# GpSimd instead of SyncE issues three of nine row transfers of slot 3 in a fused two-block kernel

### What does this kernel compute?

```python
x = _layernorm(x + _L0_attn_ref(...))   # 8 heads of 128, 2 latent KV heads, causal softmax, T = 1024
x = _layernorm(x + _L0_ffn_ref(...))    # int8-quantised product with one 128x128 matrix
x = _layernorm(x + _L1_attn_ref(...))   # 16 heads of 8, rotary positions, causal softmax
x = _layernorm(x + _L1_ffn_ref(...))    # 128 -> 512 -> 128, ternary weights, exact gelu
# x: (4, 1024, 128) float32

# the second attention:
Q = _rope(Q, freqs)
K = _rope(K, freqs)
scores = jnp.einsum('bhqd,bhkd->bhqk', Q, K) / sqrt(d)
scores = jnp.where(causal, -jnp.inf, scores)
probs = jax.nn.softmax(scores, axis=-1)
heads = jnp.einsum('bhqk,bhkd->bhqd', probs, V)
```

### What was edited?

For slot 3 alone, the step QC leaves SyncE's list and enters GpSimd's list right behind the step ("part", "own", 3), the addition into `xo` at line 1337. GpSimd waits until both transfers of the first piece have landed in DRAM and issues the same three transfers (128 rows of 512 bytes of keys, and twice 64 rows of 256 bytes of queries). They count on a semaphore of their own, `first_in`, and TensorE waits for 6 x 16 on the old one and 3 x 16 on the new. All else keeps its place in each list.

```diff
@@ -188,6 +188,7 @@
 LANDED = {"Q": 1500, "X": 1300, "KA": 1430, "KB": 1430, "KW": 2600, "QC": 2300, "QA": 3200, "QS": 2800, "W": 1500, "rope": 1500, "b2": 1500}
 ISSUE = {"Q": 1900, "KA": 1050, "KB": 950, "KW": 480, "QC": 1450, "QA": 1750, "QS": 1450, "out": 380, "W": 1300, "rope": 1300, "b2": 1500}
 WARM_UP = 12
+ELSEWHERE = {("QC", PAIRS - 1): "pool"}
 
 
 
@@ -604,6 +605,9 @@
 
 HOLDS = 200000
 ORDER = engine_orders()
+for moved, to in ELSEWHERE.items():
+    ORDER["sp"].remove(("move", *moved))
+    ORDER[to].insert(ORDER[to].index(("part", "own", PAIRS - 1)) + 1, ("move", *moved))
 ROUND = {x[1:]: n for n, x in enumerate(x for x in ORDER["pe"] if x[0] == "round")}
 NORM_OF = {"norm1": "Y", "norm2": "FF", "norm3": "Z", "norm4": "O"}
 STATS = {LATE[x[1]] if x[0] == "late" else x[1:]: n for n, x in enumerate(
@@ -750,6 +754,7 @@
         qt_in = [[sem(f"qt_in{g}{j}") for j in range(REP)] for g in range(KV0)]
         kq_out = [[sem(f"kq_out{k}{s}") for s in range(PAIRS)] for k in range(PIECES)]
         qk_in = [sem(f"qk_in{s}") for s in range(PAIRS)]
+        first_in = sem("first_in")
         rope_done, rot_done = sem("rope_done"), sem("rot_done")
         piece1, rest1, piece2, piece3 = sem("piece1"), sem("rest1"), sem("piece2"), sem("piece3")
         xo_done, half_done = sem("xo_done"), sem("half_done")
@@ -815,6 +820,17 @@
                 engine.tensor_tensor(kq3[:, s % 2, 2, :], kq_rest[:, :], kq3[:, s % 2, 1, :], ALU.subtract).then_inc(piece3, 1)
 
         block = ctx.enter_context(nc.Block())
+
+        def fetch(queue, s, landed, k_src, k_at, q_src, q_at):
+
+            queue.dma_start(KF[k_at:k_at + UNIT_HEAD_ROWS, s], k_src.rearrange("(v r) n -> r v n", v=VUNITS)).then_inc(landed, 16)
+            for j in range(HEADS_A_UNIT):
+                own_d = q_src.rearrange("(v j r) n -> j r v n", v=VUNITS, j=HEADS_A_UNIT)[j]
+                queue.dma_start(QZ[q_at + HD1 * j:q_at + HD1 * j + HD1, s, :, j, :], own_d).then_inc(landed, 16)
+
+        def fetch_first(queue, s):
+
+            fetch(queue, s, first_in if ("QC", s) in ELSEWHERE else qk_in[s], keys1_d[s][:, 0:PAIR], Q_LAST, own1_d[s][:, 0:P], K_LAST)
 
         @block.sync
         def _(sp):
@@ -871,18 +887,14 @@
                         rows = slice(HD1 * JOINT * j, HD1 * JOINT * (j + 1))
                         own_d = own1_d[arg].rearrange("(v j r) (b n) -> j (r b) v n", v=VUNITS, j=HEADS_A_UNIT, b=JOINT)[j]
                         sp.dma_start(QZ[rows, arg, :, j, :], own_d).then_inc(qk_in[arg], 16)
-                elif name in ("QC", "QS"):
-                    if name == "QC":
-                        sp.wait_ge(kq_out[0][arg], 32)
-                        (k_src, k_at), (q_src, q_at) = (keys1_d[arg][:, 0:PAIR], Q_LAST), (own1_d[arg][:, 0:P], K_LAST)
-                    else:
-                        sp.wait_ge(kq_out[2][arg], 16)
-                        (k_src, k_at), (q_src, q_at) = (last1_d[arg][:, 0:PAIR], K_LAST), (last1_d[arg][:, PAIR:], Q_LAST)
+                elif name == "QC":
+                    sp.wait_ge(kq_out[0][arg], 32)
                     sp.wait_ge(const_done, 2)
-                    sp.dma_start(KF[k_at:k_at + UNIT_HEAD_ROWS, arg], k_src.rearrange("(v r) n -> r v n", v=VUNITS)).then_inc(qk_in[arg], 16)
-                    for j in range(HEADS_A_UNIT):
-                        own_d = q_src.rearrange("(v j r) n -> j r v n", v=VUNITS, j=HEADS_A_UNIT)[j]
-                        sp.dma_start(QZ[q_at + HD1 * j:q_at + HD1 * j + HD1, arg, :, j, :], own_d).then_inc(qk_in[arg], 16)
+                    fetch_first(sp, arg)
+                elif name == "QS":
+                    sp.wait_ge(kq_out[2][arg], 16)
+                    sp.wait_ge(const_done, 2)
+                    fetch(sp, arg, qk_in[arg], last1_d[arg][:, 0:PAIR], K_LAST, last1_d[arg][:, PAIR:], Q_LAST)
                 elif name == "W":
                     of = slice(late + FF * arg, late + FF * arg + FF)
                     sp.dma_start(packB[:, of], packB_d[:, of]).then_inc(in_W, 16)
@@ -1094,7 +1106,10 @@
                         q, k = QT(slice(0, M_ROWS[0]), c, g)[:, j, P * t:P * t + P], KT[0:M_ROWS[0], g, k0:k0 + wide]
                     else:
                         if u == 0 and j == 0 and k0 == 0:
-                            pe.wait_ge(qk_in[c], 16 * 9)
+                            apart = ("QC", c) in ELSEWHERE
+                            pe.wait_ge(qk_in[c], 16 * (6 if apart else 9))
+                            if apart:
+                                pe.wait_ge(first_in, 16 * 3)
                             pe.wait_ge(in_rows, 32)
                         rows, v = slice(0, M_ROWS[1]), HEADS_A_UNIT * u + j // HEADS_A_UNIT
                         q, k = QZ[rows, c, v, j % HEADS_A_UNIT, :], keys1(rows, v, k0, wide)
@@ -1324,6 +1339,9 @@
                     pool.wait_ge(stats_ready, k + 1)
                     then(pool.tensor_scalar(var[:, k, 0:tiles], mv[:, k, 0:tiles, 1], EPS, None, ALU.add))
                     pool.tensor_tensor(rstd[:, k, 0:tiles], var[:, k, 0:tiles], minus_half[:, 0:tiles], ALU.pow).then_inc(rstd_ready, 1)
+                elif kind == "move":
+                    pool.wait_ge(kq_out[0][a[1]], 32)
+                    fetch_first(pool, a[1])
                 elif kind == "part" and a[0] == "scale":
 
                     G = a[1]
```

### What does the profiler show before the change?

The page is one execution under the profiler, slowest core; times in us unless marked ns, Lnnn a source line. Parts: engine busy times, 40 slices in busy tenths (PEclk is TensorE's granted clock), DMA queues, the critical chain, the costliest instruction groups (busy, mean ns, idle before and its releaser), DMA issues.

```text
span 215.9 us, 6765 instructions; the slowest of 8 cores (213.8 to 215.9 us)
## 1 busy us (share of the span) xinstructions
PE 195.9 (91%) x2525; PEld 122.4 (57%) x2525; DVE 169.1 (78%) x574; ACT 127.5 (59%) x262; POOL 81.9 (38%) x136
## 2 busy tenths in 40 slices
PE   7987999999999997999998999989876999999782
PEld 2564557665655764676574446556544656766371
DVE  0489998999979999988977899999730999941572
ACT  2233374647673576557466468565577668799720
POOL 8810031532798945534643044314331110022061
PEclk9999999999999999999999999999999999999998
DMA  5980003334910000241251330000044000000001
GB/s 147 256 122 12 6 17 95 86 77 132 197 11 2 0 5 2 58 118 28 77 123 49 92 77 5 1 5 3 2 112 93 6 1 5 7 1 3 3 12 36
DMA packets 17519, 11.24 MB, mean 52 GB/s; under 512 B 7109, under 2 KB 16069, under 8 KB 17477
## 3 DMA queue, kind: packets, MB, share of 16 engines
q1 hardware_dynamic: 17424, 10.64, 20.6%
q0 software_dynamic: 64, 0.18, 0.6%
HBM read 6.90 MB, written 2.23 MB: 42 GB/s over the span
## 4 chain that ended last, share of the span: by engine, by line
PE 55%; DVE 18%; issue 10%; ACT 7%; SPq 5%; DMA 3%; POOL 0%; DVEq 0%; POOLq 0%; ACTq 0%
PE ps_acc L1037 11%; PE ps_s L1045 8%; PE ps_st L1122 5%; DVE scratch L1598 5%; PE ps_acc L1030 5%; ACT probs L1161 4%; PE ps_st L1048 4%; PE ps_s L1048 3%; PE ps_st L1054 2%; SPq L853 2%; DMA QZ<-mrow_b 2%; PE ps_st L1045 2%; DVE mx L1601 1%; PE ps_s L1080 1%; PE ps_pt L913 1%
## 5 line engine op out<-in xcount | busy, mean ns | idle before, releaser
L1161 ACT ACTIVATE probs<-ps_st 128x512 f32<-128x512 f32 x152 | 84.7, 595 | 35.1 <-PE ps_st L1122 19.1
L1598 DVE CUSTOM_DVE_ANT_0 scratch<-ps_s,causal 128x256 bf16<-128x256 f32 (+3 forms) x128 | 63.3, 516 | 6.5 <-PE ps_s L1045 4.6
L1305 POOL TENSOR_SCALAR_AFFINE_SELECT probs<-probs 128x512 f32<-128x512 f32 (+1 forms) x40 | 21.7, 548 | 74.1 <-ACT probs L1161 73.7
L1601 DVE TENSOR_REDUCE mx<-ps_s 128x1 f32<-128x512 f32 x64 | 43.7, 682 | 7.3 <-PE ps_s L1048 7.2
L1045 PE MATMUL ps_s<-KT,queries 96*128 96x512 f32 (+2 forms) x96 | 32.9, 406 | 1.5 <-DVE mx L1601 1.1
L1122 PE MATMUL ps_st<-queries,KT 98*128 98x512 f32 x72 | 27.6, 435 | 0.0
L1030 PE MATMUL ps_acc<-probs,V 128*9 128x128 f32 x576 | 22.2, 273 | 2.5 <-ACT probs L1161 2.3
L1045 PEld LDWEIGHTS ps_s<-KT,queries 96*128 96x128 f32 x96 | 16.7, 189 | 10.5 <-DVE mx L1598 3.9
L1037 PE MATMUL ps_acc<-probs,V 128*32 128x256 f32 (+1 forms) x320 | 22.1, 366 | 0.2 <-issue 0.2
L1048 PE MATMUL ps_st<-QZ,KF 103*32 103x256 bf16 x448 | 20.5, 273 | 1.3 <-ACT probs L1161 0.5
L1037 PE MATMUL ps_acc<-probs,ones 128*32 128x256 f32 (+1 forms) x320 | 21.4, 358 | 0.0
(11 more groups left out here) (168 smaller groups left out, 301.6 us busy)
## 6 DMA issues: line engine op xcount, KB each, us to landing
queries<-QHL SPq DMA_DIRECT2D x24, 64.0 KB, 2.1
rope<-rope_in SPq DMA_DIRECT2D x4, 256.0 KB, 6.6
keys<-kq SPq DMA_DIRECT2D x8, 128.0 KB, 2.0
KF<-keys SPq DMA_DIRECT2D x4, 256.0 KB
packB<-packB_in SPq DMA_DIRECT2D x1, 963.0 KB, 7.7
xT<-xT_in SPq DMA_DIRECT2D x2, 256.0 KB, 5.4
xr<-xr_in SPq DMA_DIRECT2D x1, 512.0 KB, 13.8
packB<-packB_in SPq DMA_DIRECT2D x2, 256.0 KB, 3.1
```

The source lines that it names most:

```text
L1161: act.activation(probs[:, e % PROBS_RING, :], ps_st[e % ST_RING][:, :], ACT.Exp, scale=SCALE[GROUPS[E_STEPS[e][0]][0]]).then_inc(st_free, 1)
L1305: return pool.affine_select(out=view, in_=view, compare_op=ALU.is_ge, fill=0.0, base=0, pattern=[[0, heads], [1, P]], channel_multiplier=-1)
L1598: dve.tensor_tensor_reduce(out=scratch[:, m % 2, 0:w], in0=src, in1=(causal0, causal1)[l][:, 512 - w:512], scale=1.0, scalar=LOWEST, op0=A ...
L1601: dve.reduce_max(dst, src, axis=AX.X).then_inc(s_free, 1)
```

### How fast was the old version?

| | us |
|---|---|
| median of 3 runs | 217.75 (217.32 to 219.81) |
| the profiled execution, its own time | 217.77 |
| its span, slowest core (all: 213.8 to 215.9) | 215.9 |
| busy PE, DVE, ACT, POOL | 195.9, 169.1, 127.5, 81.9 |
| transfer of a piece to DRAM (`keys<-kq`), issue to landing, median | 2.0 |
| idle VectorE ahead of the first maximum of slot 3 | 7.20 |

### What did the forecast say?

Nine transfers on SyncE were taken to end the stretch before slot 3's maxima; GpSimd's delay was expected to outweigh the SyncE gain. The sum was 217.75 + 1.1 = 218.9 us, range 217.1 to 221.0.

### Faster or slower?

Change in run time: +1.5%.

The changed kernel took 220.97 us (median of 4 runs, 220.32 to 223.11), the kernel before 217.53 us (216.99 to 219.81). The ratio is 1.0146, with a 95% interval of 1.010 to 1.0192, so it is slower. The profiled execution took 221.39 us with a span of 219.5 us on its slowest core, core 7.

A forecast was written before the change was run, and what follows sets the result against it.

The forecast's parts named there:

- a slow landing of GpSimd's own transfers: Risk named against the forecast: the transfers GpSimd issues land slowly, giving 220 us or more; no chance of its own.
- Slower by over 1%: Outcome class for the whole kernel's time, chance 0.28, beside 0.68 for within 1% and 0.04 for faster by over 1%.
- SyncE is freed of 1.48 us: The issues from 159.04 to 160.52 us leave SyncE, which was held to end this stretch with nine transfers.
- its later issues move up by only 0.2 to 0.8 us: SyncE's next step reads the second piece, whose write should land at 159.7 to 160.3 us, limiting the gain.
- GpSimd's issues take 2.3 to 3.5 us: Three issues ahead of the variance step: 2.3 us at 0.76 us each, estimated up to 3.5 for more, shorter rows.
- GpSimd's steps move by 2 to 3 us: Standard deviation, norm, TensorE's XT3 and the mask before the products all come about 2 to 3 us later.
- TensorE comes to slot 3's maxima 0.5 to 1.7 us later: At slot 3's first maxima: TensorE comes 1.5 to 2.7 us later, less the 1.00 us it stood still anyway.
- The slack of about half a microsecond ahead of XT3: TensorE takes its steps in order, with about half a us of slack around XT3 and the mask.
- The 1.00 us for which TensorE stands still before the maxima: TensorE's wait until slot 3's last rows land: up to 1.00 us to win, or to absorb part of the delay.
- The delay reaches the end: Behind 167 us TensorE is nearly always busy, so the later start of the maxima should reach the kernel's end.
- The sum of 218.9 us: Forecast time of the whole kernel: 217.75 us plus 1.1 us of delay.

### Why the prediction gave the right direction and too small a time

The main cause is a chain of three links. GpSimd, given three issues of 1.84 us in all, starts its own next steps 1.57 us later. TensorE, which takes its steps in order, pauses for 0.94 us ahead of the XT3 round and for 0.60 us for the mask. After the first of these pauses its clock falls from 2.4 to 1.2 GHz on some cores. With GpSimd merely held for 2.1 us by fills and every transfer left on SyncE, the kernel took 1.0122 of the time before, against 1.0143 for the change on the same chip. With the change and the first pause filled by four idle products, the clock stayed up and the kernel took 1.003.

The measured 220.97 us lies just inside the end of the forecast range, 221.0, and that is luck. The reason given for 220 us or more was a slow landing of GpSimd's own transfers; they landed more than 2 us before they were needed, and the clock, which took the time there, was not in the forecast. Slower by over 1%, as it came out, had been given a chance of 0.28.

The forecast, point by point (`krot` is the sum that ends the rotation of slot 3's keys and queries, the last common point ahead of the moved issues):

- **SyncE is freed of 1.48 us, but its later issues move up by only 0.2 to 0.8 us, because the next one waits for the second piece's write.** Right. The next issue started 6.02 us after `krot` before (core 5) and 5.26 us after it in the change, 0.76 us sooner. The Trainium skill, page "DMA: Bandwidth & Descriptors", section "Issuing engines are not separate DMA queues", says that issuing from several engines at once only saves the issuing sequencer's time; the trace agrees, for those 0.76 us are all that was had, and with the issues put behind the mask they brought no measurable gain (1.0011).
- **GpSimd's issues take 2.3 to 3.5 us.** Too much: 0.66 us for the keys and 0.59 us for each query transfer, 1.84 us. More and shorter rows did not make them dearer than the 0.76 us of the one issue the estimate rested on. SyncE's took 0.37 and 0.48 us.
- **GpSimd's steps move by 2 to 3 us, and TensorE comes to slot 3's maxima 0.5 to 1.7 us later.** The mechanism was right and the first size too large (1.57 us). The working has a slip: 2 to 3 us less half a microsecond of slack is 1.5 to 2.5, not 2.7, and less the 1.00 us it is 0.5 to 1.5. On the cores that kept their clock, XT3 came 1.0 us later and the first maximum at 13.1 to 13.2 us after `krot`, against 12.0 to 13.1, mean 12.4: 0.8 us on the mean. The slack of about half a microsecond ahead of XT3 was there, 1.57 less 1.0 us.
- **The 1.00 us for which TensorE stands still before the maxima absorbs a part.** True of the core shown, not of the chip. Before the change, the wait for the last rows was 1.00 and 1.06 us on two cores, 0.3 to 0.4 us on two more and nothing on the other four.
- **The delay reaches the end.** Right: from the first maximum to the end every core took 48.3 to 48.4 us, before and after. In a second profiled execution of the change one core took 49.2 us.
- **The sum of 218.9 us.** Low by 2 us, because a term is missing: the clock. The forecast priced TensorE's pause as the time of the pause. The records show that behind it 16 products took 1.04 us, not 0.62, while the half clock lasted (3.4 or 6.8 us), which put the first maximum at 14.2 to 15.1 us on four of the eight cores, 1 to 2 us on top of the delay.

What this does to the chip's time is seen in the spans of cores over all compared executions (33 before, 9 changed), sorted by the mean granted clock of the core. Before, 259 of 264 had a clock over 0.99 and spanned 214.8 us on the mean. In the changed kernel 27 of 72 were over 0.99 and spanned 216.1 us, and 45 were at 0.99 or under and spanned 217.8 us. So the delay is worth about 1.2 us on the mean core and the fall about 1.8 us more where it comes. The time is that of the slowest core, and in all nine executions that was one at 0.99 or under. With the pause filled, none of 72 was at 0.99 or under, and they spanned 215.9 us. The slowest core of an execution spanned 215.9 us on the mean before, 216.9 with the pause filled and 219.1 in the change, so there the delay is worth 1.0 us and the fall 2.2 us. (In the time itself the kernel with the pause filled isn't clear of the one before: 1.003, 0.9999 to 1.006.)

The Trainium skill, page "TensorE: Matmul & The Clock Gate", section "What's actually happening", says that the clock has two levels, 1.2 and 2.4 GHz, chosen by how busy the array was lately. The windows agree: 0.50 or 1.00, and values between only where a window holds the change of level.

What stays open is why, of cores with the same pauses to within 0.1 us, some fall and some do not, and why a fall lasts 3.4 us on some and 6.8 us on others. The kernel with GpSimd held for only 1.45 us, with pauses of 0.29 and 0.60 us, showed no fall there in its profiled execution, but 7 of its 72 cores had a mean clock of 0.99 or under. And with GpSimd held for 2.1 us, one core's clock fell before the hold began, which no run here explains.

### What carries over to other kernels?

An issue costs the engine that makes it, and what counts is which step of that engine comes next and who waits for it: the same three issues cost 1.4% ahead of a layer norm's statistics and nothing behind the mask that followed. In this kernel a new pause of TensorE had two prices, its own length and the chance that the clock falls behind it; four idle products in the pause brought the ratio from 1.014 to 1.003. On eight cores, look at the wait in question on each of them, and remember that the slowest core alone is timed, so an effect that strikes some cores of every execution, not always the same ones (45 of 72 here), is paid for in full each time.

### What did the hardware show that I had not expected?

- With pauses of TensorE of 0.94 and 0.60 us, and 0.5 us of work between them, its clock fell to 1.2 GHz for 3.4 or 6.8 us on four cores of eight in one execution, on one of them already as the second pause began; pauses of 0.29 and 0.60 us at the same place brought no fall on any of the eight cores of the profiled execution.
- The edge is steep: GpSimd's steps 0.93 us late cost 0.2% (1.0022, 0.9998 to 1.0047), 1.63 us late 1.2% (1.0122, 1.0088 to 1.0157).
- A transfer issued by GpSimd held it for 0.59 to 0.66 us, whether it had 64 rows of 256 bytes or 128 rows of 512 bytes; the same ones held SyncE for 0.48 and 0.37 us.
